# VectorE's slots, key tags, row numbers and next one-hots moved within the second half of a fused graph pass

**Profiler page.** The page is one execution under the profiler, slowest core; times in us unless marked ns, Lnnn a source line. Parts: engine busy times, 40 slices in busy tenths (PEclk is TensorE's granted clock), DMA queues, the critical chain, the costliest instruction groups (busy, mean ns, idle before and its releaser), DMA issues. The chain is left out here.

```text
span 4930.9 us, 83702 instructions
## 1 busy us (share of the span) xinstructions
PE 3753.1 (76%) x17113; PEld 2898.3 (59%) x17114; DVE 3499.4 (71%) x11262; ACT 1863.8 (38%) x5506; POOL 3504.2 (71%) x3618
## 2 busy tenths in 40 slices
PE   3989898998989898989987466666666666666665
PEld 2666666666666666666665355555555455555554
DVE  8888878888887888888886555565556555566554
ACT  2333333333333333333332144444444444444443
POOL 2777777777777777777773577777777777777775
PEclk8999999999999999999998688888888888788887
DMA  3665655555565656555565344444444444644443
GB/s 123 169 174 169 174 160 168 164 166 165 166 170 159 172 161 170 164 168 164 166 164 85 93 113 112 112 112 111 112 113 112 112 113 112 110 112 112 111 113 84
DMA packets 546631, 679.29 MB, mean 138 GB/s; under 512 B 341873, under 2 KB 379359, under 8 KB 546221
## 3 DMA queue, kind: packets, MB, share of 16 engines
q0 software_dynamic: 172416, 464.26, 35.0%
q1 hardware_dynamic: 359216, 201.09, 15.3%
q10 hardware_dynamic: 14976, 13.69, 0.8%
HBM read 648.41 MB, written 29.43 MB: 137 GB/s over the span
## 5 line engine op out<-in xcount | busy, mean ns | idle before, releaser
L750 POOL DMA_INDIRECT rows<-in_x,picked x1785 | 1763.4, 988 | 639.5 <-issue 586.7
L1658 POOL DMA_INDIRECT nbr<-nodetab,nbr_idx x1700 | 1613.3, 949 | 528.4 <-issue 505.4
L796 PE MATMUL bank<-rows,hot 128*128 128x320 f32 x3570 | 1226.1, 442 | 6.6 <-DVEq L1327 4.9
L781 PE MATMUL bank<-w_edge,feats 128*128 128x258 f32 x3264 | 1001.4, 397 | 231.8 <-ACT bank L923 210.9
L923 ACT COPY bank<-b_edge 128x258 f32<-128x258 f32 x1635 | 610.5, 378 | 1361.0 <-DVE unused L1151 1359.8
L1688 PE MATMUL bank<-nbr,w 128*128 128x258 f32 x3400 | 1037.8, 469 | 93.9 <-ACT w L1731 91.8
L1720 ACT ACTIVATE w<-off,logit 128x128 f32<-128x128 bf16 x1700 | 523.7, 388 | 1207.7 <-DVE logit L1791 1207.7
L1688 PEld LDWEIGHTS bank<-nbr,w 128*128 128x128 f32 x3400 | 797.5, 242 | 284.9 <-ACT w L1731 131.3
L1151 DVE SCALAR_TENSOR_TENSOR unused<-bank,a_relu 128x258 bf16<-128x258 f32 x1632 | 684.8, 422 | 234.8 <-PE bank L781 208.0
L781 PEld LDWEIGHTS bank<-w_edge,feats 128*128 128x128 f32 x3264 | 570.8, 195 | 408.3 <-ACT bank L923 279.6
L1679 PE MATMUL bank<-ident,w 128*128 128x128 f32 x1700 | 291.8, 321 | 673.3 <-ACT w L1720 666.1
(11 more groups left out here) (347 smaller groups left out, 3867.4 us busy)
## 6 DMA issues: line engine op xcount, KB each, us to landing
feats<-in_edge SPq DMA_DIRECT2D x408, 256.0 KB, 2.9
rows<-in_edge SPq DMA_DIRECT2D x255, 128.0 KB, 3.0
rows<-in_x,picked POOLq DMA_INDIRECT x1785
nbr<-nodetab,nbr_idx POOLq DMA_INDIRECT x1700, 2.8
rows<-in_edge SPq DMA_DIRECT2D x153, 160.0 KB
nodetab<-tab ACTq DMA_DIRECT2D x52, 129.0 KB, 3.2
x_blk<-in_x SPq DMA_DIRECT2D x52, 128.0 KB, 2.1
x_rows<-u_n ACTq DMA_DIRECT2D x52, 128.0 KB
```

Of the source, the lines that this page charges most:

```text
L750: pool.indirect_dma_start(out=rows[:, STARTS[j] + s, 0:D], out_offset=None, in_=a["x"], in_offset=bass.IndirectOffsetOnAxis(ap=picked[j][: ...
L781: mm(y, feats[:, f0 * P:(f0 + 1) * P], w_edge[:], start=False, stop=True, skip_group_check=True).then_inc(o["y_ready"], 1)
L796: ins = mm(S_PS, hot[j % HR][:, s - STARTS[j], :], rows[:, s, :], start=(s == 0), stop=(s == SA - 1), skip_group_check=True)
L1658: pool.indirect_dma_start(out=nbr[:, TOFF[u] + k, :], out_offset=None, in_=nodetab, in_offset=bass.IndirectOffsetOnAxis(ap=nbr_idx[u][:, k ...
```

**Timings so far.**

| | before |
|---|---|
| time, median of 3 | 4943.81 us |
| profiled execution | 4932.75 us, span 4930.9 us |
| PE busy | 3753.1 us (76%) |
| DVE busy | 3499.4 us (71%) |
| ACT busy | 1863.8 us (38%) |
| POOL busy | 3504.2 us (71%) |
| stretch 500 to 2500 us (2000 us, fused passes) | PE 1806.34, DVE 1639.26, ACT 706.06, POOL 1459.87 us; granted clock 0.98 |

**Computes.**

```python
# layer 0: sum of messages per receiver, then a residual MLP with two layer norms
messages = concat([nodes[senders], edges64]) @ W_message
agg = segment_sum(messages, receivers)
h = layer_norm(relu(agg) + nodes, ...)
nodes_new = layer_norm(nodes + relu_mlp_skip(h, 3 layers), ...)
x = layernorm(x + nodes_new)
# layer 1: attention over the same edges, grouped by the other end
h = lrelu(x @ w_W + w_b)
edge_h = lrelu(edges128 @ ew_W + ew_b)
e_ij = concat([h[tgt], h[nbr], edge_h]) @ a_W + a_b
alpha = softmax of e_ij within each tgt
out = lrelu(segment_sum(alpha * h[nbr], tgt))
x = layernorm(x + out)
```

**Modification.** In VectorE's program of the fused pass, three of the four slots, the three key tags, the row numbers of the next pass and its first two one-hots are issued at other tiles. No instruction is added or removed, and the other engines' programs stay as they are.

| piece | tile before | tile after |
|---|---|---|
| slots 0, 1, 2, 3 | 18, 21, 26, 28 | 18, 21, 23, 27 |
| key tags 0, 1, 2 | 17, 20, 25 | 19, 25, 29 |
| base and go of the next pass | 22 | 24 |
| row numbers (local) | 23 | 25 |
| next one-hots 0, 1 | 24, 27 | 26, 28 |

```diff
-                        if kk in (18, 21, 26, 28):
-                            slots(p, (18, 21, 26, 28).index(kk))
-                        if kk in (17, 20, 25):
-                            tag_keys(p, (17, 20, 25).index(kk))
+                        if kk in (18, 21, 23, 27):
+                            slots(p, (18, 21, 23, 27).index(kk))
+                        if kk in (19, 25, 29):
+                            tag_keys(p, (19, 25, 29).index(kk))
                         if kk in hot_at:
                             one_hot(p, hot_at[kk])
                         if kk in node:
                             node[kk](p)
-                        if kk == 22:
+                        if kk == 24:
                             base_of(p + 1)
                             go_on(p)
-                        if kk == 23:
+                        if kk == 25:
                             local(p + 1, tile)
-                        if kk == 24:
+                        if kk == 26:
                             one_hot(p + 1, 0)
-                        if kk == 27:
+                        if kk == 28:
                             one_hot(p + 1, 1)
```

**Outcome.** Change in run time: +0.88%.

The changed kernel takes 4985.19 us (median of 8 runs, 4979.66 to 4989.0) against 4942.58 us of the kernel before (8 runs): the ratio is 1.0088, with a 95% interval of 1.0077 to 1.0099. That is 42.6 us more. The two profiled executions have spans of 4930.9 and 4977.8 us, 46.9 us apart.

The account below looks back on a forecast made before the run. The prediction took a loop of TensorE and VectorE, set by when VectorE starts its closing stretch before the table, as the bound. A loss of 51 x 0.54 = 28 us gave 4971 us, between 4940 and 4990.

Parts of the forecast that it names:

- The pass closes on VectorE's table: End of the 50.2 us pass: a loop of two engines, set by when VectorE starts its closing stretch and its work before the table.
- TensorE's second wait: TensorE at tile 2 of the next pass: 2.79 us for a seeded bank, until ScalarE is past the copy of p.
- TensorE runs from tile 2 to tile 27 without a gap: TensorE within a pass: no wait from tile 2 to 27, then two waits for seeded banks, 1.49 and 2.79 us.
- The work ahead of the table stays equal: VectorE, tile 17 to the table: every moved piece stays in this stretch and nothing is removed.
- idle time opens when the tag leaves tile 17: VectorE ahead of the residual of tile 18: 0.90 us freed, of which 0.54 us becomes idle time in each pass.
- 0.36 us that the residual of tile 18 would gain: VectorE at tile 18: the residual moves from 1495.38 to about 1495.02, held by TensorE's third layer, done at 1494.98.
- from there to the table it never waits for TensorE: VectorE from the residual of tile 15, after its last long idle time of 1.59 us, to the table: no waits for TensorE.
- nearly 0.1 us more: VectorE at tile 21: a possible further loss of nearly 0.1 us waiting for TensorE's product.
- TensorE's earlier start at tile 28: TensorE at tile 28: logit 25 comes about 1 us sooner, but the gain is only waited out again at tile 2.
- the sum of 28 us: Whole kernel: table, seed and TensorE's tile 2 come 0.5 to 0.6 us later per pass; 51 x 0.54 = 28 us.
- The way to a faster kernel: Early seeds at tile 28 pull node chain and next pass forward, hiding idle time: 4918 us; chance of faster 0.16.

**Why the direction and the loss per pass came out as forecast, though not where, and the rest of the loss did not.**

A pass has 32 tiles, and in each TensorE makes the product of one edge logit, which VectorE then reduces. The residuals of tiles 15 and 18 are VectorE's adds behind the second and the third layer of the node chain, the table at tile 30 is the chain's end. The passes of a kernel take one of two times, the short one or about 1 us more (long).

The main cause: VectorE's key tag of 0.90 us crossed the edge logit of tile 21. Up to that logit VectorE's lead is bounded by TensorE's own products, which come at their own pace; behind it VectorE alone sets, but for waits of about 0.2 us, the end of the node table, on which ScalarE's seeding of the next bank, TensorE's tile 2 of the next pass and the tags for its first sort wait. From the residual of tile 15 to the logit of tile 21 it took 7.24 us before and 7.02 us after; from that logit to the table 15.69 and 16.44 us. So the tag was worth 0.22 us ahead of the logit and cost 0.75 us behind it: 0.53 us in each pass, 26.5 us in all. The rest, 19.3 us, is TensorE's clock: the wait ahead of tile 2 grew from 2.79 to 3.71 us, and 23 of 49 passes, in place of 2, had a granted clock of 0.93 over the pass and were about 1 us longer.

With one tag alone moved from tile 20 to tile 23 in the kernel before, the short pass was 50.73 us, where the changed kernel has 50.72 us and the kernel before 50.18 us, and the kernel took 4984.85 us. With two tags put back ahead of tile 21 in the changed kernel the short pass was 50.39 us; the 0.21 us that stay belong to the moves that were kept (no run splits them). That kernel still took 4980.14 us, since 43 of its 49 passes were long.

Point by point:

- The pass closes on VectorE's table, and TensorE's second wait hangs on it: right. The table came 0.53 us later and the short pass grew by 0.54 us; ScalarE's wait for the table is 3.56 us, 2.66 us before. But that TensorE runs from tile 2 to tile 27 without a gap held only for passes like the one that was read, in which the clock had fallen for a while. In 19 of 49 passes before, all those at full clock, TensorE waits another 1.51 us at the first sort (tile 4) for VectorE's tags.
- The work ahead of the table stays equal, and idle time opens when the tag leaves tile 17, 0.54 us a pass: the size was right by luck, the place was wrong. The forecast was 0.90 us of tag less 0.36 us that the residual of tile 18 would gain; what came was 0.75 us less 0.22 us, at another tile. The residual of tile 18 moved by 0.10 us, and what opened was a gap of 0.65 us ahead of the slot of tile 18. It belongs to a register load that the tag had covered: with only that load moved to tile 19, the gap was gone in the trace, and the residual did come 0.36 us sooner than before. But the kernel then took 4988.68 us, no less, since VectorE waited 0.39 us for the third layer instead, and the logit of tile 21 was held by its product for 0.2 us more. With the tag back at tile 17 and all else as changed it took 4986.65 us. So the step that failed is "from there to the table it never waits for TensorE", with "there" the residual of tile 15: it did not wait only because the two tags filled the time. With one of the two gone from ahead of tile 21, VectorE waits 0.54 us for the product of tile 21, which is the last long wait for TensorE. In the forecast that product stood for "nearly 0.1 us more"; it is the bound.
- TensorE's earlier start at tile 28 is waited out again at tile 2: right, 1.49 us became 0.46 us there, and 2.79 us became 3.71 us here. What was left out is what that longer wait does. The key tag at tile 29 stands behind the logits that let TensorE go on, and ahead of the table, so it adds to that wait in full: the wait was 3.71 us in the kernels with a tag at tile 29, with two tags put back too, and 2.79 us in the short passes of the two in which a single tag of the kernel before was moved. Behind it, in 23 of 49 passes, the granted clock falls to 0.50, the lower of the two levels (1.2 in place of 2.4 GHz; measured over 5.1 us behind the wait), and these passes are 0.96 us longer. That is 19.3 us net of the 2 long passes before, the term that the sum of 28 us did not have and most of why 42.6 us came out. With 2.3 us of extra products put into the empty wait, every pass was short, the clock was 1.00 and the kernel took 4959.08 us.
- The clock had fallen before the change too, in 30 of 49 passes. In 28 of them it was 0.97 over the pass and cost nothing: these passes lack the 1.51 us wait at the first sort and take the same 50.18 us, so the slower products fill that wait. The trace before had both the falls and two passes with 0.93 and 51.55 us, the sign that a longer wait could cost more.
- The way to a faster kernel, that the seeds that come early at tile 28 pull the next pass forward: it did not come about, and the trace before spoke against it with the 2.79 us at tile 2.

The Trainium skill, page "TensorE: Matmul & The Clock Gate", section "HAM oscillation — how this bites in real kernels", describes this pattern: a wait that returns in each turn of a loop lets the clock drop, and each next group starts at half rate. The trace agrees, with a clock of 0.50 for the 5.1 us behind the wait of 3.71 us, though here in 23 of 49 passes and not in each.

For the gap at the slot, the Trainium skill, page "Perfetto Trace Analysis", section "DVE / Act Engine Instruction (TENSOR_ADD, Activation, etc)", says that the sequencer goes on to the next instruction once it has queued one. That fits the trace: a load that the sequencer does alone is hidden while long work is queued (no idle time at the slot before, with a tag of 0.98 us ahead) and is seen as 0.65 us of "issue" when only a logit is.

What stays open: what decides in which passes the clock falls, and for how long. The changed kernel with the tags at 17, 20 and 29 has 43 long passes of 49, with waits of 0.72 and 3.71 us; the changed one 23, with 0.46, 0.18 and 3.71 us. And whether the later row numbers and one-hots would be worth something by themselves: they were not run without a tag at tile 29.

**What to carry to other kernels.**

When two engines hand the lead to each other within a loop, find the last point at which the one that ends the loop still follows the other, with its pieces taken out: work ahead of that point is cheap, work behind it is paid, even if neither shows idle time today (here 0.22 us ahead of it and 0.75 us behind it for a tag of 0.90 us). An engine without idle time may have none only because movable work fills it. Read more than one pass: the one that was read for the forecast had no wait at the first sort, and 19 of 49 had one of 1.51 us. And look at how the waits of TensorE are split: the waits for seeded banks add up to 4.28 us before (1.49 and 2.79) and 4.35 us after (0.46, 0.18 and 3.71), but with most of them in one piece 23 passes in place of 2 ran long at the lower clock, which cost 19.3 us beside the 26.5 us of the later table.

**What was not expected of the hardware.**

- A register load from memory in VectorE's program shows as 0.65 us of idle time in each of the 51 passes (33.3 us in all) when the instruction ahead of it is short, and as none behind a tag of 0.98 us. The 0.65 us were not the price: with the load moved, the kernel was no faster.
- The clock also falls where no single wait is as long as 3.71 us. With one tag of the kernel before moved behind tile 21, the waits are 2.03 us at tile 28 and 2.79 us at tile 2, and 17 of 49 passes are 1.39 us longer (52.12 against 50.73 us), at a granted clock of 0.93. The kernel before, with 1.49 and 2.79 us, has the lower clock for a while in 30 of 49 passes, and only 2 of them, those with 0.93 over the pass, are longer.
- A fall of the clock can be free: 28 passes with 0.97 take 50.18 us like those with 1.00.
- Five extra fp32 products a pass, in a wait of 3.71 us, made the changed kernel 26 us faster (4985.19 to 4959.08 us).
